# When the matrix engine reads the places of a span, and when its counts are written

**Profiler page.** The page is one execution under the profiler, slowest core; times in us unless marked ns, Lnnn a source line. Parts: engine busy times, 40 slices in busy tenths (PEclk is TensorE's granted clock), DMA queues, the critical chain, the costliest instruction groups (busy, mean ns, idle before and its releaser), DMA issues. The chain is left out here.

```text
span 5754.6 us, 81933 instructions
## 1 busy us (share of the span) xinstructions
PE 3297.5 (57%) x19921; PEld 2749.0 (48%) x19952; DVE 4012.6 (70%) x11837; ACT 2059.1 (36%) x4997; POOL 2483.0 (43%) x2471
## 2 busy tenths in 40 slices
PE   0783555555514843444669456666664466676763
PEld 0332545554513642333569356655663355565652
DVE  5774777777558777777321567887887568778786
ACT  0673444444410002222100035555553034555552
POOL 0003777777710000000000277777770477777760
PEclk6895666666657986777889667777776567778776
DMA  3694555555523633333556266666661366666661
GB/s 104 267 381 156 149 149 149 149 151 147 154 62 87 187 100 134 148 147 147 219 192 242 80 180 199 200 200 200 201 197 47 105 190 200 203 196 203 197 181 41
DMA packets 607849, 955.07 MB, mean 166 GB/s; under 512 B 66136, under 2 KB 403464, under 8 KB 589786
## 3 DMA queue, kind: packets, MB, share of 16 engines
q1 hardware_dynamic: 484338, 625.01, 32.5%
q0 software_dynamic: 118064, 322.86, 20.1%
q10 hardware_dynamic: 5048, 2.49, 0.2%
HBM read 576.77 MB, written 373.33 MB: 165 GB/s over the span
## 5 line engine op out<-in xcount | busy, mean ns | idle before, releaser
L1356 POOL DMA_INDIRECT k_rows<-kv_conv,src_i x1616 | 1625.9, 1006 | 2315.5 <-DVEq L1872 1823.8
L1356 POOL DMA_INDIRECT k_rows<-fused_table,pidx_i x808 | 822.3, 1018 | 283.5 <-issue 170.6
L1903 PE MATMUL pQX<-QX,onehotT 128*128 x3232 | 671.9, 372 | 431.9 <-DVE weight_terms L1769 331.3
L1903 PEld LDWEIGHTS pQX<-QX,onehotT 128*128 128x128 f32 x3232 | 583.3, 267 | 495.2 <-issue 494.4
L1918 PE MATMUL pA<-summands,onehot_sum 128*128 128x136 f32 x3040 | 612.0, 362 | 269.1 <-DVE more_sums L1805 243.4
L1528 PE MATMUL pQX<-QX,onehotT 128*128 x1616 | 447.8, 448 | 464.2 <-DVE rule_scores L1493 449.6
L1968 ACT ACTIVATE away<-iota,dloc 128x128 f32<-128x128 f32 x1616 | 516.0, 390 | 542.7 <-PE pA L1918 534.9
L1918 PEld LDWEIGHTS pA<-summands,onehot_sum 128*128 128x128 f32 x3040 | 533.6, 256 | 326.3 <-issue 180.2
L1768 DVE TENSOR_TENSOR products<-k_rows,pQX 128x512 f32<-128x512 f32 x404 | 275.1, 681 | 494.7 <-DMA k_rows<-kv_conv,src_i 492.9
L1528 PEld LDWEIGHTS pQX<-QX,onehotT 128*128 128x128 f32 x1616 | 372.6, 289 | 486.7 <-issue 486.7
L902 DVE TENSOR_SCALAR onehot_src<-iota_half,bucket_local 128x128 bf16<-128x128 bf16 x1408 | 347.2, 247 | 163.2 <-PE counts_ps L928 157.3
(11 more groups left out here) (481 smaller groups left out, 6337.1 us busy)
## 6 DMA issues: line engine op xcount, KB each, us to landing
second_halves<-k_rows SPq DMA_DIRECT2D x606, 256.0 KB, 3.0
v_rows_back<-second_halves SPq DMA_DIRECT2D x404, 256.0 KB, 4.1
fused_table<-fused_rows SPq DMA_DIRECT2D x200, 512.0 KB, 5.1
pair_matrices<-counts SPq DMA_DIRECT2D x88, 1024.0 KB, 3.8
pair_counts<-pair_matrices SPq DMA_DIRECT2D x50, 1600.0 KB, 6.3
rows<-second_halves SPq DMA_DIRECT2D x202, 256.0 KB, 2.9
k_rows<-kv_conv,src_i POOLq DMA_INDIRECT x1616
k_rows<-fused_table,pidx_i POOLq DMA_INDIRECT x808
```

What stands on the lines that cost most here:

```text
L1356: pool.indirect_dma_start(out=slots[:, g, e, :], out_offset=None, in_=table, in_offset=bass.IndirectOffsetOnAxis(ap=indices[:, k:k + 1], a ...
L1903: ins = pe.matmul(pQX[:, e, 0:D + H], OT[:, (n - 1) % 2, e, :], net.QX[:, bass.ds(t, 1), 0:D + H], start=True, stop=True)
```

**Timings so far.**

| | before |
|---|---|
| median of three runs | 5744.9 us (5737.29 to 5744.96) |
| profiled execution, its time / its span | 5756.4 us / 5754.6 us |
| first clearing matmul to last copy of the stage | starts at 2179.8 us and 2806.6 us of the span |
| PE, DVE, ACT busy over the whole span | 57%, 70%, 36% |

**Task.**

```python
def _segment_sum(src, seg, n):
    return jax.ops.segment_sum(src, seg, n)
...
xs = x * norm_in[:, None]
h = jax.ops.segment_sum(xs[s], d, num_segments=N)          # layer 1; layer 2 has the same form
return h * norm_out[:, None]
```

**Modification.** PE's load of the 17 words stands behind the clearing matmuls, and waits until the transfer of two spans earlier has landed; a new semaphore counts the loads, and the transfer of a span waits until the load of the next span is done.

```diff
@@ pair_counts
         onehot_ready, counted, evicted = (net.loop_sem(n) for n in ("onehot_ready", "counted", "evicted"))
+        places_read = net.loop_sem("places_read")
...
                 def count(i, b, n):
-                    pe.load(regs, table[0:1, n * WORDS:n * WORDS + SPAN + 1])
-                    place = [pe.snap(r, min_val=0, max_val=SPAN - 1) for r in regs[0:SPAN]]
-                    before = pe.snap(regs[SPAN], min_val=0, max_val=SPAN)
                     pe.wait_ge(evicted.sem, evicted.after(n + 1))
                     for q in range(SPAN // GS):
                         pe.matmul(pC[:, b, q * GS:(q + 1) * GS, :], zero[:, 0:P], zero[:, :], start=True, stop=False,
                                   skip_group_check=True)
+                    pe.wait_ge(kept[b].sem, kept[b].after(16 * i + 16))
+                    pe.load(regs, table[0:1, n * WORDS:n * WORDS + SPAN + 1])
+                    pe.sem_inc(places_read.sem, 1)
+                    place = [pe.snap(r, min_val=0, max_val=SPAN - 1) for r in regs[0:SPAN]]
+                    before = pe.snap(regs[SPAN], min_val=0, max_val=SPAN)
...
                     sp.wait_ge(evicted.sem, evicted.after(n + 3))
                     sp.wait_ge(kept[1 - b].sem, kept[1 - b].after(16 * i + 16 * b + 16))
+                    sp.wait_ge(places_read.sem, places_read.after(min(n + 2, bk.SPANS)))
                     sp.dma_start(bk.pairs[:, bass.ds(col, SPAN * P)].rearrange("p (e q) -> p e q", q=P),
                                  AS[:, b, 0:SPAN, :]).then_inc(kept[b].sem, 16)
```

**After the run.** New time over old: 0.9977, so close to no change.

| | before | after |
|---|---|---|
| median | 5744.3 us (10 runs, 5737.29 to 5748.09) | 5729.91 us (10 runs, 5725.43 to 5732.78) |
| ratio to before | | 0.9977, 95% interval 0.9967 to 0.9986 |
| span of the profiled execution | 5754.6 us | 5730.5 us |
| stage, first clearing matmul to start of the last copy | 2179.8 to 2806.6: 626.8 us | 2178.3 to 2788.3: 610.0 us |

The kernel became 14.4 us faster, about a tenth of the 139 us that were forecast. The stage shows it: 16.8 us shorter in the profiled executions, of which the one of before took 5756.4 us, 12 us above its median.

What follows compares the result with a forecast made beforehand. The prediction took loads stretched over two transfers to bound the stage; transfer 3.8, load 1.35 and hand-overs 0.3 us make 5.45, taken as 5.5 a span, 484 us against 623, 139 us less: kernel 5604 us, range 5575 to 5645.

Steps and rivals of the forecast that it cites:

- the 139 us that were forecast: Predicted gain over the whole stage: 88 spans at 5.5 us, 484 us against 623, reaching the kernel's end.
- The stage is bound by PE's load of the words, and DVE runs dry behind it: In the stage, loads stretching over two transfers set the 14.17 us pair; DVE idles 3.67 us a pair, 157.3 us overall.
- The forecast's cap on the gain: DVE's idle time over the stage, 157.3 us, was taken as the most the change could gain.
- A load is short when no transfer is under way, and long because of the transfers: PE's 17-word load: 1352 ns without a transfer, up to 7467 ns when it starts together with one.
- A ring, in which each span takes one transfer, one load and the hand-overs between them, 5.5 us: Per span after the change: transfer 3.8 us, load 1.35 us, hand-overs about 0.3 us, 5.45 us, taken as 5.5.
- the forecast of 484 us for the stage: Stage time after the change: 88 spans at 5.5 us, against 623 us before.
- the forecast of 5604: Predicted time of the whole kernel after the change, in us, with range 5575 to 5645 us.
- The 0.3 us for the hand-overs: Estimated cost of the three hand-overs per span between transfer and load, about 0.3 us.
- The rival that was named: Loads keep some 4.3 us, in series with each transfer: 8.4 us a span, kernel 5860 us; chance of slower 0.06.
- PE's clearing, its matmuls and ACT's copy fit beside the transfer: Within each span, this work was claimed to fit beside the 3.8 us transfer, adding nothing to the 5.45 us.

**Why the prediction was wrong.**

The main cause of the measured outcome: half of PE's loads of 17 words are long by their start address, and the new order puts those long loads in line with the transfers of the count matrices. After the change the words of an even span load in 1.36 us and those of an odd span in 4.05 us, with no transfer of matrices under way. With the spans' rows in the on-chip table set 80 instead of 72 bytes apart in the changed kernel, and nothing else altered, all 88 loads took 1.36 us and the kernel 0.9771 of the time before; with those rows moved by 8 bytes all took 4.03 us and the kernel 1.0172. The 44 loads of odd spans, each 2.69 us longer than a short one, are 118 of the 125 us by which the gain of 14.4 us stayed below the 139 that were forecast.

Point by point:

- *The stage is bound by PE's load of the words, and DVE runs dry behind it.* Right. When the rows alone were set 80 bytes apart in the kernel before, DVE was busy for 400 of 400 us and the kernel took 5583.3 us beside 5751.31 us. The forecast's cap on the gain, DVE's 157.3 us of waiting for PE, was a little low: this run gained 168 us. Before the change DVE was busy for 459 of the 626 us from 2180 to 2806, which leaves 167.
- *A load is short when no transfer is under way, and long because of the transfers.* This is the step that failed. The trace of before had long loads, up to 7.47 us, always beside transfers, and short ones always without; but the long ones were also always those of odd spans. Two causes lay on top of each other there. The address makes 4.05 of 1.36 us; the transfers stretch 4.05 to some 7.2 us. The second part is real: with the waits taken out again the long loads went back to about 7 us. The first part was taken for the second. One load in that trace told them apart, the first long one of the stage. Its line, the transfers' view from 2183.4 to 2186.1 us, and the stage's first transfer:

```profile
L915 PEldq TENSOR_LOAD <-span_table_row x1: 4972/4972/4972, 2183.5 to 2183.5; - x1
...
DMA packets 0, 0.00 MB, mean 0 GB/s; under 512 B 0, under 2 KB 0, under 8 KB 0
...
2186.19 0.37 SPq L958 DMA_DIRECT2D pair_matrices<-counts  x1
```

This load ran for 2.7 us, twice the 1.35 us of a short one, without a packet moving, and was still not done.
- *A ring, in which each span takes one transfer, one load and the hand-overs between them, 5.5 us.* The form of the ring was right, its load term was wrong for every second span. Starts of transfers lie 5.65 us apart across a short load and 8.08 us across a long one. With 44 loads 2.69 us longer the forecast of 484 us for the stage becomes 602, and the trace shows 610. Where all loads were short, the starts lay 5.66 us apart and the kernel was 131.5 us faster, close to the 139 that were forecast. (5744.9 less 139 is 5606, so the forecast of 5604 lay 2 us below its own sum.) The 0.3 us for the hand-overs was an estimate that no row showed; with all loads short, 5.66 less 3.9 for the transfer and 1.36 for the load leaves 0.4 us.
- *The rival that was named: the load is long for another reason than the transfers and keeps its mean of 4.3 us, and the kernel takes 5860 us.* Half came true. The reason was indeed another one, but taking the transfers away did shorten the long loads, from 7.2 to 4.05 us. The mean fell to 2.70 us, so the time came out between that rival and the forecast. With every load at 4.03 us, by the rows moved 8 bytes, the kernel took 5850.73 us, close to that rival's time.
- *PE's clearing, its matmuls and ACT's copy fit beside the transfer.* Where all loads were short, yes: DVE waited only 28.0 us for PE in the whole stage, instead of 157.3.

The 14.4 us are what is left between two orders of nearly equal length. After the change a pair of spans takes 13.81 us, of which two transfers of 3.8 us, a short load and a long one make 13.0; before, it took 14.28 us. Moving the load behind the clearing, without any wait, gave a ratio of 0.9976; with both waits it was 0.9977, so no gain clear of the noise is left for the waits as a whole. Without the waits the hidden clearing brought little, as PE's matmuls behind the long load ran slower (the odd span's 16 one-hot matmuls 2.34 us against 1.91). In the one pair of spans that was read, the granted clock over this work was 0.59, against 0.72 in the kernel before, and PE had stood idle ahead of it for 6.34 and 7.24 us. No run tried the clock by itself.

**What to carry to other kernels.**

When an instruction has two durations, list them in order of time and ask for everything that changes with the same beat, addresses included, before one cause is blamed; the shortest duration of half the instances is no price for the other half. A wait that keeps two things apart puts them in line, so it pays only where the overlap costs more than the shorter of the two; here a row that is padded by two words was worth 168 us in the kernel before, without any wait, and with rows padded in both kernels the one with the waits was the slower, 5619.77 us against 5583.3. Look at where the rows of a table start when a sequencer loads several words from it: here the same 17 words took 1.36 or 4.03 us by that.

**What the runs showed of the hardware.**

- PE's load of 17 words from on-chip memory took 1.36 us (1350 to 1382 ns) at starts 0, 80, 160, ... bytes from the first row, and 4.03 us (4031 to 4042 ns) with all of these starts 8 bytes later. That is 80 ns a word and 237 ns a word. Starts other than 0 and 8 bytes off a 16-byte step from the first row were not tried, and what makes the difference was not shown. PE's loads of four words in the trace of before, at starts that are multiples of 16 bytes from the first, took 333 ns in the median, 83 ns a word:

```profile
L1390 PEldq TENSOR_LOAD <-tile_t x808: 327/333/859, 520.9 to 5579.4; - x162
```

- Transfers of 1024 KB under way stretched such a load: from 1.36 to 2.19 us in the mean (3.07 at most) where the starts are a multiple of 16 bytes from the first, and from 4.05 to 7.13 us in the mean where they are 8 bytes off (7.00 in the run without the waits).
